# Sixteen first-hop blocks of an 8192-node graph kernel summed while the adjacency matrix streams in

### What is the reference?

```python
deg = clip(sum(adj, axis=1) + 1, 1)
z = concat([x, (adj @ x + x) / deg], axis=1) @ W0 + b
z = relu(z)
y = layernorm(x + z / max(norm(z), 1e-12))
h = y
for k in range(2):                      # two hops
    h = tanh(concat([adj @ h, h], axis=1) @ W1[k])
out = layernorm(y + h)
```

### Which lines change?

Of the 36 first-hop blocks of the tail, 16 on or above the diagonal, all in block rows 0 to 3, are summed in the stream, after the y of their columns is known. Twenty entries (10 lines of a table, two halves each) of one or two units stand in every second pair, from pair 6 of row 2 to pair 4 of row 7. VectorE expands the units into a small buffer of their own, TensorE sums them in one PSUM bank, ScalarE copies the sum out, TensorE multiplies it with the weight, and VectorE adds that to `own`, which the tail adds to its row in any case. The tail keeps 20 first-hop blocks, in another order of rows. Buffers are laid over one another to make room for the new one, so that some waits and the places of some small stages move: `z` of the stream now shares memory with `featT`, GpSimd's range sums of two blocks run in each of rows 1 to 4 of the loop, and the count check stands later in the tail.

```diff
+UPPER_ROWS = [(2, 6, 0, (0, 1)), (3, 2, 1, (1,)), (3, 6, 0, (2,)), (4, 2, 1, (2,)), (4, 6, 2, (2, 3)), (5, 2, 0, (3,)),
+              (5, 6, 1, (3, 4)), (6, 2, 3, (3, 4)), (6, 6, 2, (4, 5)), (7, 2, 0, (4, 5))]
+UPPER = [(NB * J + k + 2 * h, row, h, cols) for J, k, row, cols in UPPER_ROWS for h in range(2)]
+IN_STREAM = {(row, col) for _, _, row, cols in UPPER_ROWS for col in cols}
+UPPER_AT = {at: n for n, (at, _, _, _) in enumerate(UPPER)}
-ONE_ROWS = [6, 5, 4, 7, 3, 2, 1, 0]
+ONE_ROWS = [4, 5, 3, 1, 0, 2, 6, 7]
...
+    def rest(m):
+        return [col for col in range(ONE_ROWS[m], NB - 1) if (ONE_ROWS[m], col) not in IN_STREAM]
...
+            def save_upper(n):                                       # ScalarE
+                act.wait_ge(upper_done, UPPER_UNITS[n + 1])
+                if n > 0:
+                    act.wait_ge(upper_weighed, n)
+                act.activation(upper_sum[:, :], upper[:, :], ACT.Copy, scale=1.0 / (BIT * Y_SCALE)).then_inc(upper_saved, 1)
...
+                    if J * NB + k - 2 in UPPER_AT:
+                        save_upper(UPPER_AT[J * NB + k - 2])
...
+            def multiply_upper(n):                                   # TensorE
+                _, row, h, cols = UPPER[n]
+                pe.wait_ge(upper_expanded, n + 1)
+                if n > 0:
+                    pe.wait_ge(upper_added, n)
+                pe.wait_ge(y_ready, cols[-1] + 1)
+                pass_wait(pe)
+                for v, col in enumerate(cols):
+                    for a in range(TB):
+                        mm = pe.matmul(upper[:, :], y_pair[:, col * TB + a, :], upper_ring[:, v, a, :],
+                                       start=v + a == 0, stop=col == cols[-1] and a == TB - 1, skip_group_check=True)
+                    mm.then_inc(upper_done, 1)
+
+            def weigh_upper(n):
+                pe.wait_ge(upper_saved, n + 1)
+                for t in range(4):
+                    mm = pe.matmul(upper[:, t * D:(t + 1) * D], upper_sum[:, t * P:(t + 1) * P], w_y[:, :],
+                                   start=True, stop=True, skip_group_check=True)
+                mm.then_inc(upper_weighed, 1)
...
                 if g + 1 < PAIRS:
                     pack((g + 1) // NB, 2 * ((g + 1) % NB))
...
+                if J > 0 and k == NB - 1:
+                    weigh_y(J - 1)
+                if g in UPPER_AT:
+                    multiply_upper(UPPER_AT[g])
                 mm = multiply_x(J, 2 * k + 1)
...
-                if J > 0 and k == NB - 1:
-                    weigh_y(J - 1)
+                if g - 1 in UPPER_AT:
+                    weigh_upper(UPPER_AT[g - 1])
...
+            def expand_upper(n):                                     # VectorE
+                _, row, h, cols = UPPER[n]
+                if n > 0:
+                    dve.wait_ge(upper_done, UPPER_UNITS[n])
...
+                for bit in range(8):
+                    shift, op = (6 - bit, ALU.logical_shift_left) if bit < 7 else (1, ALU.logical_shift_right)
+                    ins = dve.tensor_scalar(bits[:, :, :, bit * NW // 4:(bit + 1) * NW // 4], words, shift,
+                                            0x40404040, op, ALU.bitwise_and)
+                ins.then_inc(upper_expanded, 1)
+
+            def add_upper(n):
+                _, row, h, _ = UPPER[n]
+                into = own[:, row, h * 4 * D:(h + 1) * 4 * D]
+                dve.wait_ge(upper_weighed, n + 1)
+                dve.wait_ge(own_saved, row + 1)
+                dve.tensor_tensor(into, into, upper[:, 0:4 * D], ALU.add).then_inc(upper_added, 1)
...
+                if second == 0 and g - 3 in UPPER_AT:
+                    add_upper(UPPER_AT[g - 3])
+                if second == EXPAND_SECOND and g - 1 + second in UPPER_AT:
+                    expand_upper(UPPER_AT[g - 1 + second])
```

More of the change, by code:

```diff
@@ L42 @@
           [7, 0, 6, 1, 5, 2, 4, 3], [7, 0, 1, 6, 2, 3, 5, 4], [7, 0, 1, 2, 6, 3, 4, 5], [7, 0, 1, 2, 3, 4, 5, 6]]
-ONE_ROWS = [6, 5, 4, 7, 3, 2, 1, 0]
+UPPER_ROWS = [(2, 6, 0, (0, 1)), (3, 2, 1, (1,)), (3, 6, 0, (2,)), (4, 2, 1, (2,)), (4, 6, 2, (2, 3)), (5, 2, 0, (3,)),
[3 more added lines that the diff above has]
+UPPER_AT = {at: n for n, (at, _, _, _) in enumerate(UPPER)}
+UPPER_UNITS = [sum(len(part[3]) for part in UPPER[:n]) for n in range(len(UPPER) + 1)]
+ONE_ROWS = [4, 5, 3, 1, 0, 2, 6, 7]
 TWO_ROWS = [0, 1, 2, 3, 4, 5, 6, 7]
@@ L57, in both @@
         units.extend([(m, col, 0), (m, col, 1)])
+    def rest(m):
+        return [col for col in range(ONE_ROWS[m], NB - 1) if (ONE_ROWS[m], col) not in IN_STREAM]
     for m in range(3):
-        for col in range(ONE_ROWS[m], NB - 1):
+        for col in rest(m):
             both(m, col)
@@ L64, in unit_order @@
     for m in range(3, NB):
-        for col in range(ONE_ROWS[m], NB):
+        for col in rest(m):
             both(m, col)
+        both(m, NB - 1)
     for m in range(NB, LAST):
@@ L96 @@
 TURN_PAIR = 5
+CHECK_UNIT = 10
+EXPAND_SECOND = 1
 LN_EPS = 1e-5
@@ L126, in gnn_kernel @@
         marks = sb("marks", [P, 2, QH, BLK], F8)
+        raw_rest = raw_at + RING * TB * HALF
         agg_more = over("agg_more", marks_at, [P, BLK], F32)
@@ L136, in gnn_kernel @@
         zpart = sb("zpart", [P, NB, TB * D], F32)
+        own_at = place()
         own = sb("own", [P, NB, TB * D], F32)
+        signs = over("signs", own_at + 6 * (4 * TB * D), [P, 2, 2 * BLK], U8)
+        sq_stream = over("sq_stream", own_at + 5 * (4 * TB * D), [P, TB * D], F32)
+        sq = over("sq", raw_rest, [P, TB * D], F32)
+        z = over("z", raw_rest + 4 * TB * D, [P, TB * D], F32)
+        range_sums = over("range_sums", own_at + 4 * (4 * TB * D), [P, TB * D], F32)
+        inside = over("inside", raw_rest + 8 * TB * D, [P, N // P], F32)
         agg = [sb("agg", [P, BLK], F32), agg_more]
+        featT_at = place()
         featT = sb("featT", [P, HALF], F32)
-        z = sb("z", [P, TB * D], F32)
-        sq = sb("sq", [P, TB * D], F32)
+        z_stream = over("z_stream", featT_at, [P, TB * D], F32)
+        upper_ring = sb("upper_ring", [P, 2, TB, HALF], F8)
+        upper_sum = sb("upper_sum", [P, HALF], F32)
         src = own[:, 0, :]
-        square_of = own[:, NB - 1, :]
         norms2 = sb("norms2", [P, N // P], F32)
-        signs = sb("signs", [P, 2, 2 * BLK], U8)
         nonzero = sb("nonzero", [P, PIECES], F32)
@@ L171, in gnn_kernel @@
         features = [general[:, n * each:(n + 1) * each].rearrange("p (t d) -> p t d", d=D + 1) for n in range(3)]
-        accx = psum("accx", [P, 4, HALF], F32)
+        accx = psum("accx", [P, 3, HALF], F32)
+        upper = psum("upper", [P, HALF], F32)
         accy = psum("accy", [P, 2, HALF], F32)
@@ L176, in gnn_kernel @@
         ps_epi = psum("ps_epi", [P, HALF], F32)
-        acc = [[accx[:, 3, :], accx[:, 0, :]], [accx[:, 1, :], accx[:, 2, :]], [accy[:, 0, :], accy[:, 1, :]]]
+        acc = [[upper[:, :], accx[:, 0, :]], [accx[:, 1, :], accx[:, 2, :]], [accy[:, 0, :], accy[:, 1, :]]]
         banks = [ps_pack, ps_epi]
@@ L199, in gnn_kernel @@
         x_ready = sem("x_ready")
+        upper_expanded = sem("upper_expanded")
+        upper_done = sem("upper_done")
+        upper_saved = sem("upper_saved")
+        upper_weighed = sem("upper_weighed")
+        upper_added = sem("upper_added")
         ranged = sem("ranged")
@@ L383, in save_y @@
                                scale=1.0 / (BIT * Y_SCALE)).then_inc(y_saved, 1)
+            def save_upper(n):
[3 more added lines that the diff above has]
+                act.activation(upper_sum[:, :], upper[:, :], ACT.Copy, scale=1.0 / (BIT * Y_SCALE)).then_inc(upper_saved, 1)
             def save_y_turn(J):
                 act.wait_ge(y_turned, J + 1)
+                act.wait_ge(y_done, J + 1 if J < NB - 1 else Y_ALL)
                 if J > 0:
@@ L483, in range_of @@
             def range_of(I):
-                high, sums = parts[:, I * TB:(I + 1) * TB, 0:D], tiles(square_of)
+                high, sums = parts[:, I * TB:(I + 1) * TB, 0:D], tiles(range_sums)
                 pool.wait_ge(x_ready, 2 * NB)
@@ L512, in _ @@
                 deviation(2 * J + 2)
-                range_of(J)
-            range_of(NB - 1)
+                if J < NB // 2:
+                    range_of(2 * J)
+                    range_of(2 * J + 1)
             for half in range(2):
@@ L696, in multiply_unit @@
                 if begins:
-                    if m < 2:
-                        pe.wait_ge(x_saved, BANKS * NB - 2 + 2 * m if m + h > 0 else BANKS * (NB - 1))
+                    if m + h == 0:
+                        pe.wait_ge(upper_added, len(UPPER))
+                    elif m < 2:
+                        pe.wait_ge(x_saved, BANKS * NB - 2 + 2 * m)
                     elif m == 2:
@@ L758, in _ @@
                 multiply_unit(u)
-                if u == 4:
+                if u == CHECK_UNIT:
                     check_sums()
@@ L872, in sum_x @@
                     dve.wait_ge(y_done, J)
```

(49 more changed lines are left out.)

### What did one profiled run look like?

How to read it: one execution, slowest core, us unless ns; L and a number is a source line. 1 busy time by engine, 2 the same in 40 slices (tenths; PEclk the granted TensorE clock), 3 DMA queues, 4 the chain that set the end, 5 groups by cost and what they waited for, 6 DMA issues and landing times. The chain is left out here.

```text
span 1119.7 us, 27040 instructions
## 1 busy us (share of the span) xinstructions
PE 945.7 (84%) x11154; PEld 683.3 (61%) x11154; DVE 788.9 (70%) x2042; ACT 560.6 (50%) x600; POOL 120.9 (11%) x136
## 2 busy tenths in 40 slices
PE   3777667767778878888888888899999999999996
PEld 3776666666667767767666766456555544444443
DVE  3887896986986886887797797744555566665664
ACT  3877777877877878778877774011100000000000
POOL 2000130130130120130120130200000000000001
PEclk9998888888989998999899999999999999999998
DMA  9999999999999999999999994000000000000000
GB/s 341 387 392 408 408 408 407 403 407 408 389 408 408 400 404 408 382 399 408 389 385 406 392 392 183 1 1 1 1 1 1 1 11 9 11 6 5 10 10 21
DMA packets 87595, 274.65 MB, mean 245 GB/s; under 512 B 21936, under 2 KB 21936, under 8 KB 87472
## 3 DMA queue, kind: packets, MB, share of 16 engines
q1 hardware_dynamic: 84928, 272.27, 62.3%
q10 hardware_dynamic: 2544, 0.62, 0.3%
HBM read 270.78 MB, written 2.10 MB: 244 GB/s over the span
## 5 line engine op out<-in xcount | busy, mean ns | idle before, releaser
L369 ACT ACTIVATE signs<-raw 128x2048 uint8<-128x2048 uint32 x256 | 488.8, 1910 | 140.6 <-DMA raw<-in_adj 139.9
L598 PE MATMUL accx<-parts,planes 128*128 128x129 f16 x4096 | 290.7, 236 | 115.8 <-DVE planes L849 114.7
L598 PEld LDWEIGHTS accx<-parts,planes 128*128 128x128 fp8e4 x4096 | 270.3, 106 | 129.7 <-issue 129.3
L828 DVE TENSOR_SCALAR marks<-raw 128x2048 uint8<-128x2048 f32 x256 | 305.2, 1229 | 47.5 <-DMA raw<-in_adj 38.8
L999 DVE TENSOR_SCALAR ring<-packed 128x256 uint32<-128x256 uint32 (+1 forms) x864 | 174.5, 276 | 66.6 <-PE accx L706 41.8
L548 PE MATMUL ps_pack<-pow,marks 128*128 128x32 bf16 x4096 | 123.8, 177 | 24.7 <-DVE marks L828 23.6
L548 PEld LDWEIGHTS ps_pack<-pow,marks 128*128 128x128 fp8e4 x4096 | 117.9, 96 | 38.3 <-issue 31.7
L706 PE MATMUL accx<-ring,x_pair 128*128 128x512 fp8e4 x640 | 139.6, 379 | 0.0
L849 DVE TENSOR_SCALAR planes<-packed 128x256 uint32<-128x256 uint32 x512 | 115.8, 299 | 7.0 <-DVE packed L835 0.5
L622 PE MATMUL accy<-planes,y_pair 128*128 128x512 fp8e4 x448 | 112.6, 396 | 0.0
L706 PEld LDWEIGHTS accx<-ring,x_pair 128*128 128x128 f16 x640 | 62.7, 98 | 74.1
(11 more groups left out here) (108 smaller groups left out, 630.7 us busy)
## 6 DMA issues: line engine op xcount, KB each, us to landing
raw<-in_adj SPq DMA_DIRECT2D x256, 1024.0 KB, 11.0
out<-result SPq DMA_DIRECT2D x7, 256.0 KB, 2.6
zpart<-in_x SPq DMA_DIRECT2D x6, 256.0 KB, 12.4
zpart<-in_x ACTq DMA_DIRECT2D x2, 256.0 KB, 11.5
out<-result SPq DMA_DIRECT2D x2, 128.0 KB, 2.0
w_own<-in_L_gnn_W ACTq DMA_DIRECT2D x4, 16.0 KB, 9.6
w_own<-in_L_gnn_W SPq DMA_DIRECT2D x4, 16.0 KB, 9.1
bias<-in_L_gnn_b ACTq DMA_DIRECT2D x1, 32.0 KB, 11.1
```

What stands on the lines that cost most here:

```text
L369: act.activation(signs[:, piece % 2, :], raw[:, piece % SLOTS, :].bitcast(U32), ACT.Sign, accum_out=nonzero[:, piece:piece + 1]).then_inc( ...
L598: mm = pe.matmul(row_products(tile), planes[:, at, a, q * P:(q + 1) * P], parts[:, I * TB + a, 0:PARTS], start=k == 0 and a == 0 and tile ...
L828: dve.tensor_scalar(out_ap.bitcast(U8), raw[:, piece % SLOTS, :], 1.0, 64.0, ALU.is_equal, ALU.mult).then_inc(marked, 1)
```

### How fast was the old version?

| what | us |
|---|---|
| median of 3 runs (1120.12 to 1122.15) | 1121.93 |
| the profiled execution's own time | 1121.52 |
| its span | 1119.7 |
| TensorE (PE) matmuls busy in the span | 945.7 (84%) |
| VectorE (DVE) busy | 788.9 (70%) |
| ScalarE (ACT) busy | 560.6 (50%) |

### Did it help?

Change in run time: +2.4%.

| | before | after |
|---|---|---|
| median, us (4 runs each) | 1121.03 | 1147.86 |
| ratio (95% interval) | | 1.0239 (1.0221 to 1.0257) |
| span of the profiled execution, us | 1119.7 | 1146.8 |
| start of VectorE's last planes expansion (pair 63), us | 693.6 | 779.5 |
| from there to the end, us | 426.1 | 367.3 |

Forecast were 1089 us and a range of 1076 to 1106. The tail did about what was forecast: it became 58.8 us shorter (55.3 in the sum; where the other 3.5 come from is not shown). The stream became 85.9 us longer, where the sum had 22.

The account below looks back on a forecast made before the run. The prediction took full transfers (396 GB/s) to limit the stream and TensorE the tail. 1122 - 55 (tail) + 18 (delay at the stream's end) + 4 (waits for sums) = 1089 us, between 1076 and 1106.

Parts of the forecast that it names:

- The tail: In the tail, where TensorE is always busy: 32 units of 1.73 us, 55.3 us, leave the end one for one.
- the sum: Whole kernel: 1122 - 55 from the tail + 18 stream delay + 4 for waits = 1089 us.
- the slack of the pairs: Stream: 0.5 to 0.8 us free per lower pair, 1.5 without y products; carried delay about 18 us at the stream's end.
- the waits for their sums: Stream loop: waiting for the previous sum to be added costs a few us more, 4 in the total.
- VectorE's expanding as a small cost: Stream: VectorE's expanding of the units fits into the 2.77 us that it waits for the packing.
- the mechanism named for a slower end: Stream: every pair already runs at its loop, not the transfers; all 55 us come back, 1132 us; slower 0.04.
- 20 small products and waits: Stream, in the slower case: 20 weight products and waits of 0.5 us stand on top of the returned 55 us.

### Why was the prediction wrong?

**Main cause.** From row 2 on the stream's pace is set by a loop between TensorE and VectorE that is run through once per pair (one block of the matrix, worked in two halves): multiply, pack, save the bits, expand the planes, multiply. The change put its units in the middle of that loop, in front of the second half, so that packing, saving and expanding moved back by their whole length. The 20 pairs that hold added units took 256.6 us instead of 198.5. With the units moved behind the pair's last product and nothing else changed, the kernel took 1094.6 us instead of 1147.9: the place alone cost 53.2 us.

**The second cause.** To make room in memory, z of the stream was laid over the buffer from which a finished row's small products are read, and these products (3.6 us) moved from the end of the row's last pair into the same loop. The prediction didn't price that move at all. With these products back at the end and z in memory of its own, the kernel took 1121.3 us, 26.6 less. With both moves undone together it took 1069.1 us, and the start of the stream's last expansion went back from 779.5 to 699.8 us, so the two account for 79.7 of the 85.9 us by which the stream had grown.

**The step that failed: the slack of the pairs.** The sum gave every pair 0.5 to 1.5 us of room, most of it as the difference between 10.3 to 10.6 us of transfer and a loop of 9.81 us, and let the room of quiet pairs take up the delay of loaded ones; of the units' 55.3 us and the waits for their sums, 22 us were to remain in the stream. The stream grew by 85.9 us, and the 16 pairs that hold neither units nor a row's end took nothing back: 173.1 us instead of 168.7. Two readings behind that room were wrong. First, a full transfer at 396 GB/s was taken for the stream's limit. That rate gives 10.6 us a pair; the 10.3 us belong to 408 GB/s, which the same kernel moved in row 1 (stretch, length, PE, PEld, DVE, ACT, POOL, granted clock, DMA, GB/s):

```profile
100.00:200.00 100.00, 69.46 (x1206) 65.34 (x1207) 78.60 (x154) 76.75 (x78) 12.93 (x11) 0.83 1.03 408
```

So 396 was already what the loop asked for; a row's 33.6 MB need 82.2 us at 408, and rows 1 to 6 took 83 to 86. Second, 9.81 us was read from one lower pair without row-finishing work on VectorE. In row 6 of the kernel before the eight pairs took 9.3, 12.2, 9.8, 9.8, 10.6, 11.9, 9.8 and 12.5 us, 86.0 in all: the pairs with finishing stages and the row's end had used up what the short ones left over. With only the place of the row products changed, into the loop, the kernel before itself took 18.7 us more, 17.0 of them at five row ends; its stream had no room to speak of.

The waits of the kernel before would have told. From 250 to 700 us, by what waited, for what, and us in total, times, longest:

```profile
PE accx L598 <- DVE planes L849: 70.4, 37, 3.6
DVE packed L835 <- PE ps_pack L548: 57.9, 29, 4.3
...
DVE marks L828 <- DMA raw<-in_adj: 6.7, 7, 2.5
```

TensorE and VectorE wait 128 us for each other, and VectorE 6.7 us for data. ScalarE's 94 us of waiting for data in the same stretch say little, since its counting stands beside the loop and has time to spare (ScalarE is busy 76 of 100 us from 500 to 600).

"Perfetto Trace Analysis" of the Trainium skill, section "Identifying the Most-Contended Engine", says to judge transfers by the rate that they reach and not by how busy the DMA engines are. The trace agrees: the DMA share of the kernel before was 1.01 to 1.03 at 394 GB/s and at 408 alike.

**What was right.** The tail: 55.3 us were to leave, 58.8 did. VectorE's expanding as a small cost: with seven of eight of its added instructions left out, the changed kernel took 6.0 us less. And the mechanism named for a slower end, at a chance of 0.04, is what happened: every pair runs at its loop, and all 55 us come back. Its 1132 us were 16 too few. The 10 us that it put on top for 20 small products and waits don't show in this size (the 20 pairs grew by 58.1 us in all), and the 26.6 us of the moved row products were missing.

### What carries over to other kernels?

Before work goes into the "free" time of a stage, look at whether the engines wait for data or for each other; when they wait for each other, the free time lies at certain places of the loop, and the same work can cost its whole length at one place and little at another, as the 32 units did here. Full DMA engines didn't show slack here; a rate below the best that the same kernel reaches (396 against 408 GB/s) was the sign that there was none. And price every move that a change needs to make room, not only the work that it is about.

### What did the runs show of the hardware that was not expected?

A longer wait cost twice. Behind the end of row 6 in the changed kernel TensorE had waited 4.40 us and ran the next product at half of the clock; a pair later the same product ran at full clock (stretch, length, PE, PEld, DVE, ACT, POOL, granted clock, DMA, GB/s):

```profile
697.70:701.20 3.50, 3.45 (x33) 3.48 (x34) 3.46 (x6) 0.00 (x0) 0.00 (x0) 0.50 0.36 85
712.20:714.20 2.00, 1.94 (x33) 1.95 (x34) 2.00 (x2) 1.87 (x2) 0.00 (x0) 1.00 0.00 0
```

0.50 is 1.2 of 2.4 GHz, and 32 matmuls take 3.62 us at it instead of 1.98. Less work didn't raise the clock: with seven of eight matmuls of the units left out, at the same places, the mean granted clock was 0.924 instead of 0.938, and 39.5 us left where the matmuls' own time was 48. That is one run, and its clock was already lower ahead of the first unit (0.83 against 0.89 from 200 to 260 us), so that how much of the fall comes from the missing matmuls is not shown. With all the matmuls where TensorE would have waited, and the row products out of the loop, the mean was 0.957.
